# Six graph layers on one core: passes of 256 columns gather each unit of edges once into a ring of 40 units, and the destination one-hots move to DRAM

## What was changed

Passes of 256 columns now have a ring of 40 units, filled with each of the 196 units once, in the order of the edges. The walk's steps look up the place of their unit and how many units must have landed, in small tables that the preparation computes. GpSimd waits for a unit's landing itself, two units later, and counts it in `landed`. The products go to a double buffer `parts` instead of back into the gathered rows. Passes of 512 columns keep their gathers. In all passes, the one-hots by node come from DRAM as bf16, one transfer of 128 x 1024 per group, instead of a ScalarE copy from bytes in SBUF; the first node phase writes them there.

```diff
+UNIT_RING = 40
+AHEAD = 2
...
+            v.tensor_scalar(need_i[:, :], unit_f[:, :], 1.0, None, ALU.add)
+            v.tensor_scalar(turn_f[:, :], unit_f[:, :], float(UNIT_RING), None, ALU.is_ge)
...
+            v.scalar_tensor_tensor(turn_f[:, :], turn_f[:, :], -float(UNIT_RING), unit_f[:, :], ALU.mult, ALU.add)
+            v.drain()
+            v.tensor_copy(at_i[:, :], turn_f[:, :]).then_inc(s_t, 1)
...
-                    v.tensor_scalar(sb["onehot_T"][:, bass.ds(g * GE, GE)], dst_bcast[:, p, :], sb["lane"][:, 0:1],
+                    v.tensor_scalar(of_nodes[:, p, :], dst_bcast[:, p, :], sb["lane"][:, 0:1],
                                     None, ALU.is_equal).then_inc(st["oh_used"].sem, 1)
...
+                    act.wait_ge(*st["oh_used"].at(g + 1))
+                    act.dma_start(io["onehot_T"][bass.ds(g * P, P), :], of_nodes[:, p, :]).then_inc(
+                        st[f"oh_out{p}"].sem, 16)
...
+    by_unit = not wide
...
-        rows = [tmp(f"rows{r}", [P, GROUP, CW]) for r in range(ring)]
+        if by_unit:
+            units = tmp("units", [P, UNIT_RING * UROW])
+            parts = tmp("parts", [P, 2, GROUP, CW])
+            last_maxima = tmp("last_maxima", [P, 2, R8])
+        else:
+            rows = [tmp(f"rows{r}", [P, GROUP, CW]) for r in range(ring)]
...
-        onehot_T = tmp("onehot_T", [P, GROUP, P], BF16)
+        onehot_T = tmp("onehot_T", [P, 2, GROUP, P], BF16)
...
+        def units_of(kind, g):
+            _, got = nc.values_load_multi_w_load_instructions(
+                sb["unit_at"][0:1, bass.ds(g * GROUP_UNITS, GROUP_UNITS)], engines=(kind,), min_val=0,
+                max_val=UNIT_RING - 1, skip_runtime_bounds_check_because="a unit's place is a remainder")
+            return [units[:, bass.ds(place * UROW, UROW)].rearrange("p (j c) -> p j c", c=L.row) for place in got]
+
+        def units_needed(eng, g):
+            return eng.value_load(sb["unit_need"][0:1, bass.ds(g * GROUP_UNITS + GROUP_UNITS - 1, 1)], min_val=1,
+                                  max_val=UNITS)
...
+                sp.wait_ge(*st["er_ps"].at(g - 1))
+                sp.dma_start(onehot_T[:, p, :, :].rearrange("p s e -> p (s e)"),
+                             io["onehot_T"][bass.ds(g * P, P), :]).then_inc(st[f"turned{p}"].sem, 16)
...
+            def landed(k):
+                pool.wait_ge(*st[f"rows{k % ring}"].at(16 * UNIT * (k // ring + 1)))
+                pool.sem_inc(st["landed"].sem, 1)
+
+            if by_unit:
+                for k in range(UNITS):
+                    free = k - UNIT_RING + BLOCKS - 1
+                    if free >= 0:
+                        pool.wait_ge(*st["message_act"].at(len(act_steps) * (free // GROUP_UNITS + 1)))
+                        if dve_steps:
+                            pool.wait_ge(*st["message"].at(len(dve_steps) * (free // GROUP_UNITS + 1)))
+                    pool.sem_inc(st["gathering"].sem, 1)
+                    if k >= AHEAD:
+                        landed(k - AHEAD)
+                    for j in range(UNIT):
+                        at = (k % UNIT_RING) * UROW + j * L.row
+                        gather(units[:, at:at + L.row], sb["src_by_tile"][:, UNIT * k + j:UNIT * k + j + 1],
+                               st[f"rows{k % ring}"].sem)
+                for k in range(UNITS - AHEAD, UNITS):
+                    landed(k)
...
+                from_units = units_of(mybir.EngineType.DVE, g)
+                dve.wait_ge(*st["landed"].at(units_needed(v, g)))
+                for k, unit in enumerate(from_units):
+                    tiles = slice(k * UNIT, (k + 1) * UNIT)
+                    if L.edge_term:
+                        m = v.tensor_tensor(el[:, p, tiles], unit[:, :, F],
+                                            sb["edge_term"][:, bass.ds(g * GROUP + k * UNIT, UNIT)], ALU.add)
+                    else:
+                        m = v.tensor_copy(by_tile(el[:, p, 0:R8])[:, tiles, :], unit[:, :, F:F + H])
+                m.then_inc(st["el"].sem, 1)
...
+                if by_unit and dve_steps:
+                    from_units = units_of(mybir.EngineType.DVE, u)
...
-                        v.tensor_tensor(per_head(R[:, s, 0:F], H), per_head(R[:, s, 0:F], H),
+                        row = from_units[s // UNIT][:, s % UNIT, 0:F] if by_unit else R[:, s, 0:F]
+                        v.tensor_tensor(per_head(R[:, s, 0:F], H), per_head(row, H),
...
-                if copied:
-                    pe.wait_ge(*st["el"].at(g + 1))
-                else:
-                    pe.wait_ge(*st[f"rows{r}"].at(16 * GROUP * (c.turn(ahead) + 1)))
-                nc.tensor.transpose(ps_el_turned, el[:, p, :] if copied else rows[r][:, :, F], ident[:, :]).then_inc(
-                    st["el_ps"].sem, 1)
+                pe.wait_ge(*st["el"].at(g + 1))
+                nc.tensor.transpose(ps_el_turned, el[:, p, :], ident[:, :]).then_inc(st["el_ps"].sem, 1)
...
-            def turned(g):
-                act.wait_ge(*st["er_ps"].at(g))
-                nc.scalar.activation(onehot_T[:, :, :].rearrange("p s e -> p (s e)"),
-                                     sb["onehot_T"][:, bass.ds(g * GE, GE)], ACT.Copy).then_inc(
-                                         st["turned_sb"].sem, 1)
...
                     act.wait_ge(*st["diff"].at(g))
+                    if by_unit:
+                        act.wait_ge(*st["summed"].at(GROUP_UNITS * (u - 1)))
+                        if L.self_loop:
+                            nc.scalar.activation(R[:, :, F + H:F + 2 * H], by_tile(last_maxima[:, q, :]), ACT.Copy)
+                        from_units = units_of(mybir.EngineType.Activation, u)
...
+                        row = from_units[s // UNIT][:, s % UNIT, :] if by_unit else R[:, s, :]
                         for h in range(H):
-                            m = nc.scalar.activation(R[:, s, h * D:(h + 1) * D], R[:, s, h * D:(h + 1) * D],
+                            m = nc.scalar.activation(R[:, s, h * D:(h + 1) * D], row[:, h * D:(h + 1) * D],
                                                      ACT.Copy, scale=R[:, s, F + h:F + h + 1])
```

More of the change, by code:

```diff
@@ L168, in prepare @@
         block_i = tmp("block_i", [P, WALK_ROWS], I32)
+        turn_f = tmp("unit_turn", [P, WALK_ROWS])
+        past = tmp("unit_past", [P, WALK_ROWS])
+        at_i = tmp("unit_at_i", [P, WALK_ROWS], I32)
+        need_i = tmp("unit_need_i", [P, WALK_ROWS], I32)
         src_rows = tmp("src_rows", [P, WALK_ROWS, UE], I32)
@@ L230, in _ @@
             act.dma_start(sb["block_of"][0:1, :], io["walk_block"][0:WALK].unsqueeze(0)).then_inc(s_bi, 16)
+            act.wait_ge(s_t, 3)
+            with nc.allow_non_contiguous_dma(reason="one number per unit"):
+                for name, numbers in (("walk_unit_at", at_i), ("walk_unit_need", need_i)):
+                    act.dma_start(io[name].rearrange("(k p) -> p k", p=P), numbers[:, :]).then_inc(s_b, 16)
+            act.wait_ge(s_b, 48)
+            for name in ("unit_at", "unit_need"):
+                act.dma_start(sb[name][0:1, :], io["walk_" + name][0:WALK].unsqueeze(0)).then_inc(s_bi, 16)
             act.wait_ge(s_g[1], 16 * WALK_ROWS)
@@ L254, in _ @@
             act.wait_ge(s_pen, 16 * (1 + WALK_ROWS))
-            act.wait_ge(s_bi, 16)
+            act.wait_ge(s_bi, 48)
         @blk.gpsimd
@@ L273, in _ @@
             v = nc.vector
-            dve.wait_ge(s_in, 128)
+            dve.wait_ge(s_in, 144)
             v.tensor_scalar(last[:, :], last[:, :], 7, None, ALU.arith_shift_right)
@@ L289, in _ @@
             v.tensor_scalar(block_f[:, :], block_f[:, :], float(P), None, ALU.mult)
+            v.tensor_scalar(need_i[:, :], unit_f[:, :], 1.0, None, ALU.add)
+            v.tensor_scalar(turn_f[:, :], unit_f[:, :], float(UNIT_RING), None, ALU.is_ge)
+            v.drain()
+            for turn in range(2, -(-UNITS // UNIT_RING)):
+                v.tensor_scalar(past[:, :], unit_f[:, :], float(turn * UNIT_RING), None, ALU.is_ge)
+                v.drain()
+                v.tensor_tensor(turn_f[:, :], turn_f[:, :], past[:, :], ALU.add)
+                v.drain()
+            v.scalar_tensor_tensor(turn_f[:, :], turn_f[:, :], -float(UNIT_RING), unit_f[:, :], ALU.mult, ALU.add)
+            v.drain()
+            v.tensor_copy(at_i[:, :], turn_f[:, :]).then_inc(s_t, 1)
             dve.wait_ge(s_att, 16)
@@ L355, in _ @@
         def _(pe):
-            pe.wait_ge(s_in, 128)
+            pe.wait_ge(s_in, 144)
             for n, rows in enumerate((src_f, dst_f, ends, starts, ea_rows)):
@@ L460, in node_phase @@
             flat = tmp("onehot_bytes", [P, 2, GROUP, P], U8)
+            of_nodes = tmp("onehot_nodes", [P, 2, GE], BF16)
         split = min(512, L.proj) if L else 0
@@ L846, in _ @@
                 for p in range(2):
-                    act.wait_ge(*st[f"oh_out{p}"].at(16 * ((GROUPS + 1 - p) // 2)))
+                    act.wait_ge(*st[f"oh_out{p}"].at(32 * ((GROUPS + 1 - p) // 2)))
         if L:
```

(98 more changed lines are left out.)

22 lines of the change are left out of this document (10 added, 12 removed).

## The computation

```python
feat = (x @ W).reshape(n, H, D)
el, er = einsum('nhd,hd->nh', feat, attn_l), einsum('nhd,hd->nh', feat, attn_r)
e = leaky_relu(el[src] + er[dst], slope)
m = segment_max(e, dst, num_segments=n)
ex = exp(e - m[dst])
alpha = ex / segment_sum(ex, dst, num_segments=n)[dst]
out = segment_sum(alpha[:, :, None] * feat[src], dst, num_segments=n)
```

## Where the time went without the edit

| | before |
|---|---|
| median of 3 runs | 4338.7 us (4336.8 to 4340.15) |
| the profiled execution | 4343.25 us, its span 4341.5 us |
| busy, share of the span | PE 80%, DVE 65%, POOL 61%, ACT 58% |
| gathers of the passes (L993) | 2640, 947 ns each |
| mean granted TensorE clock | 0.815 |
| moved by DMA | 650.25 MB |

### Profiler output for the unedited kernel

One profiled execution on the slowest core, in us unless ns is written; L12 is line 12 of the kernel. 1 busy time (PEld: TensorE's weight loads), 2 busy tenths in 40 slices (PEclk: granted clock), 3 DMA queues, 4 the chain that ended last, 5 costly groups with the idle time before them and its releaser, 6 DMA issues. The chain is left out here.

```text
span 4341.5 us, 78141 instructions
## 1 busy us (share of the span) xinstructions
PE 3484.2 (80%) x15162; PEld 2494.2 (57%) x15163; DVE 2829.3 (65%) x9332; ACT 2534.0 (58%) x7613; POOL 2629.4 (61%) x2900
## 2 busy tenths in 40 slices
PE   0458989668999986889876989865999995689994
PEld 0236666436777765666654666643777774456663
DVE  7867777777888874444444455566778788454445
ACT  0147777438999974555534555533788872355552
POOL 0267777347777715777735777734777760577772
PEclk9977777778999996776787677777999998677766
DMA  4754444347777723444455444446777763444444
GB/s 169 218 149 127 128 128 128 90 148 223 218 218 218 219 81 105 120 119 120 120 134 145 118 120 119 119 118 198 223 221 221 220 193 84 107 120 120 119 119 130
DMA packets 330843, 650.25 MB, mean 150 GB/s; under 512 B 70969, under 2 KB 199322, under 8 KB 330202
## 3 DMA queue, kind: packets, MB, share of 16 engines
q0 software_dynamic: 155168, 467.51, 39.2%
q1 hardware_dynamic: 165344, 172.72, 13.4%
q10 hardware_dynamic: 10202, 8.69, 0.6%
HBM read 590.86 MB, written 57.78 MB: 149 GB/s over the span
## 5 line engine op out<-in xcount | busy, mean ns | idle before, releaser
L993 POOL DMA_INDIRECT e_rows<-dram_rows_table,src_of x2640 | 2499.0, 947 | 1158.4 <-issue 721.3
L1217 PE MATMUL e_ps_sum<-e_rows,e_onehot 128*128 128x260 f32 (+3 forms) x7040 | 2290.1, 468 | 44.2 <-DVE acc L1115 34.4
L1217 PEld LDWEIGHTS e_ps_sum<-e_rows,e_onehot 128*128 128x128 f32 x7040 | 1473.1, 226 | 326.5 <-issue 66.6
L1296 ACT ACTIVATE e_rows<-e_rows 128x64 f32<-128x64 f32 (+3 forms) x5500 | 1611.2, 378 | 0.2
L1264 ACT ACTIVATE e_onehot_T<-onehot_nodes 128x1024 bf16 (+1 forms) x330 | 348.0, 1054 | 1018.3 <-PE e_ps_logits L1187 965.7
L1115 DVE TENSOR_TENSOR acc<-acc,e_ps_sum 128x520 f32 (+3 forms) x1320 | 672.2, 509 | 268.4 <-PE e_ps_sum L1217 127.0
L1033 DVE TENSOR_TENSOR_SCAN e_ps_logits<-e_pens,e_ps_logits 8x128 f32<-8x128 bf16 (+2 forms) x330 | 138.0, 418 | 442.0 <-PE e_ps_logits L1177 439.7
L1303 ACT ACTIVATE e_onehot<-e_bytes_in 128x1024 f32<-128x1024 uint8 x330 | 345.4, 1047 | 44.3 <-PE e_ps_sum L1217 44.3
L1095 DVE TENSOR_TENSOR e_rows<-e_rows,e_ps_weights 128x512 f32<-128x512 f32 (+1 forms) x660 | 343.6, 556 | 0.0
L872 PE MATMUL n_ps_proj<-n_wx,n_hT 128*128 128x258 f32 (+5 forms) x1100 | 329.8, 445 | 0.0
L859 PE MATMUL n_ps_hT<-ident,n_h 128*128 128x128 f32 x400 | 85.2, 320 | 277.5 <-DVE n_h L562 210.2
(11 more groups left out here) (162 smaller groups left out, 3429.7 us busy)
## 6 DMA issues: line engine op xcount, KB each, us to landing
e_rows<-dram_rows_table,src_of POOLq DMA_INDIRECT x2640
e_bytes_in<-dram_onehot SPq DMA_DIRECT2D x330, 128.0 KB
e_pens<-dram_pen SPq DMA_DIRECT2D x1265, 8.0 KB
n_dst_bcast<-dram_dst_local SPq DMA_DIRECT2D x55, 256.0 KB, 3.9
ea_in<-in_edge_attr SPq DMA_DIRECT2D x4, 3136.0 KB, 10.9
dram_rows_table<-n_tb SPq DMA_DIRECT2D x75, 128.5 KB, 2.8
dram_x_mid<-n_x_out SPq DMA_DIRECT2D x75, 128.0 KB, 2.3
n_in_x<-dram_x_mid SPq DMA_DIRECT2D x75, 128.0 KB, 2.6
```

Of the source, the lines that this page charges most:

```text
L993: nc.gpsimd.indirect_dma_start(out=rows[r][:, s, 0:L.row], out_offset=None, in_=io[f"rows{n}"][:, :], in_offset=bass.IndirectOffsetOnAxis( ...
L1217: mm = nc.tensor.matmul(ps_sum[k % sum_bufs][:, 512 * h:512 * h + HALF], onehot[:, q, s, :], rows[r][:, s, HALF * h:HALF * (h + 1)], start ...
L1296: m = nc.scalar.activation(R[:, s, h * D:(h + 1) * D], R[:, s, h * D:(h + 1) * D], ACT.Copy, scale=R[:, s, F + h:F + h + 1])
```

## On the chip

Run time went up by 4.0%.

The changed kernel takes 4511.2 us (median of 4 runs, 4509.7 to 4515.5), before 4337.8: a ratio of 1.040, 95% interval 1.038 to 1.042. It is 173 us slower, where 143 us faster was forecast.

What follows compares the result with a forecast made beforehand. The prediction took GpSimd's gathers to bound the 256-column passes, with the PE and VectorE chain close behind. From 4338.7 us it took 144 (narrow passes) and 10 (wide passes), added 10 (first node phase): 4195 us, between 4100 and 4295.

Steps and rivals of the forecast that it cites:

- The gathers set the pace before: 256-column passes: GpSimd's 440 gathers at 1.25 us take 550 us a pass, 10.0 us per group of eight.
- At most 60 us less a pass: 256-column passes: 392 gathers instead of 440, 490 us a pass; at most 240 us less in all, not all expected.
- The chain from group to group would lengthen "a little": 256-column passes: register loads, small VectorE reads, later landings and a ScalarE wait lengthen the PE-VectorE chain; estimate 9.35 us a group.
- 36 us less a pass: 256-column passes: saving estimated at 9.35 us a group, 144 us less in four passes.
- ScalarE's wait for free products: 256-column passes: ScalarE's new wait for free parts, listed among what lengthens the group chain; no separate size given.
- The first node phase: Storing 14.4 MB more of one-hots in about 140 us, with DMA engines busy 0.69, adds an estimated 10 us.
- The wide passes: Two 512-column passes: lose a 1.06 us ScalarE copy per group, gain a 256 KB read; 10 us less in both.
- The way to a slower kernel that the forecast named: Narrow passes: register loads, ScalarE's wait, late landings make groups 10.2 us; with node phase, about 4390 us; slower chance 0.09.

## Afterwards

### Why the prediction was wrong

The main cause is a new step on the path from one group of eight tiles to the next: reads at the end of VectorE's slot. In the passes of 256 columns VectorE now loads places and a landing count into registers and copies the source logits out of the ring in four pieces, after the last exponent of its slot. The next group's scan of the logits cannot start until TensorE has turned those copies. On average of pass 3 it takes 1.28 us to the first copy and 0.67 us more to the turn. The two layers with one head and no term per edge had no such copy before, and a group whose rows had landed went from the last exponent to the next scan in 1.31 us; now such a group takes 2.45. Groups take 10.3, 10.9 and 10.2 us on average in passes 3, 4 and 6 and 11.2 in pass 1 (the first three of a pass left out), against 10.0 before.

Two runs moved these reads. With them ahead of the exponents on VectorE, and nothing else changed, the four passes took 2281 us instead of 2424 and the kernel 4359.5 us instead of 4511.2. With the reads done by ScalarE in passes 1, 3 and 6, these three took 580, 540 and 544 us instead of 638, 586 and 585, 144 us less, and the kernel 4344.7 us; pass 4, where only the place of ScalarE's other register loads changed, took 603 instead of 616.

The step shows in the groups in two ways. In pass 3 the quickest groups grew from 8.3 to 9.3 us. And 21 of 54 groups, measured from scan to scan, took over 11 us, where 11 had before. All 21 ran at a granted clock of 0.50 to 0.51, the level of 1.2 GHz, and in one of them TensorE was busy 11.47 of 11.83 us. With the reads moved, in either way, one group over 11 us was left. The groups under 10.5 us took 9.46 us on average, and with the reads moved 9.64 (on VectorE) and 9.33 (on ScalarE), so what the moves gave back in this pass came mainly from the slow groups. That the place of the reads costs the time is shown; why with it so many groups run at the lower clock is not.

The steps of the forecast, one by one:

- **The gathers set the pace before: right.** With the ring of units taken out again, these passes went back to 570 to 577 us, the time of 440 gathers and a tail. Even with late reads from fixed places added to the kernel before, the passes kept 10.0 us a group (10.15 in pass 1), and pass 3 still waited for gathers.
- **At most 60 us less a pass by 392 gathers at 1.25 us: 15 to 32 us of it came on GpSimd, none in the time of the passes.** The gathers took 1.32 us each, for GpSimd also waits for landings and places (21.9 and 17.4 us of 400), and the last was issued 15 to 32 us earlier than before.
- **The chain from group to group would lengthen "a little", to 9.35 us a group: this step failed.** Groups took 10.2 to 11.2 us, 0.9 to 1.9 us more than forecast, and 36 us less a pass became 11 to 63 us more. The list of what the change adds was complete, but no price stood beside it, and the forecast did not ask where in the slot the additions fall: behind the last exponent, where in passes 3 and 6 only TensorE's turn had stood before the next scan. It called the chain closely behind the gathers; VectorE's 94.1 us of waits for the turn, 2.4 us a group where 1.17 us were enough when the rows had landed, show slack between the two, which the new step used up. The forecast also left out that TensorE's clock could change: in pass 3 the quick kind of group took 9.3 to 9.9 us, near the 9.35, and the kind at 0.50 took 11.0 to 12.1. With the reads off VectorE pass 3 is 32 us shorter than before, so the 36 us were a fair price for the rest of the ring.
- **ScalarE's wait for free products was named as a burden, and is none.** It idled 222 us of 400 there; with four buffers it idled 211 us for the exponents instead, and the kernel took 4503.7 us.
- **The first node phase: right in kind, four times too small.** 42 us, not 10. VectorE waited 61.3 us for the 256 KB stores, which two buffers could not cover, where it had waited 5.4 us for stores before; its one-hots by node became quicker (480 ns instead of 749, 55 times), which paid 15 us of it. Four buffers brought 23 us back, and the kernel took 4480.7 us. One-hots alone, without the ring, made the kernel 35 us slower (4371.4 us).
- **The wide passes: 4 us less, not 10.** Without ScalarE's copy they hardly moved, so it was not what mainly held them.

The way to a slower kernel that the forecast named, a longer chain of register loads, late landings and ScalarE's wait at 10.2 us a group, is in part what happened: the register loads did it, not ScalarE's wait, and no run shows a share of the landings in it. It was also larger: 4511 us, not 4390.

What stays open is how the place of the reads acts on TensorE's clock, and so how the loss divides between the longer step and the clock. Over 400 us the clock was 0.71 in pass 3 and 0.61 in pass 4, before 0.70 and 0.72; with the reads on ScalarE pass 3 had 0.79, and pass 4, where they stayed on VectorE, 0.63. So the mean clock of pass 3 was as before, but lower than with the reads moved. No run parted the step from the clock. That the fourth pass loses most of the passes with one head is explained in part: there the four reads also add the term per edge, and the step takes 1.43 us to the first read and 0.92 us to the turn, against 1.29 and 0.68 in the third over the whole pass.

### What to carry to other kernels

When a change frees an engine that sets the pace, the next limit is the chain between iterations, and whatever the change adds should be placed on that chain before it is summed as engine time: here a step of two microseconds at its end, about one of them new in the quickest groups, cost more than 48 gathers a pass saved. The longest wait in a profile need not matter; ask what would start sooner if it were gone (here nothing). And a read that needs registers belongs on an engine that idles, or early in the slot, where later work covers it.

### What the runs showed of the hardware

Reading a small table into registers and using them as addresses is dear beside small operations. In the groups where VectorE waited for nothing else, it idled on average 1.06 us in pass 1, 1.26 us in pass 3 and 1.40 us in pass 4 before four reads of about 0.2 us each. These are its register loads over 400 us of pass 3 (shortest, median and longest in ns):

```profile
L1007 DVEq TENSOR_LOAD <-unit_at x39: 340/344/354, 1826.8 to 2218.1; - x39
...
L1014 DVEq TENSOR_LOAD <-unit_need x39: 312/315/321, 1827.3 to 2218.5; - x39
```

So the two loads, of four registers and of one, make about half of the stretch (in one group 0.66 of 1.31 us from the first load to the first copy). The rest is register arithmetic, checks and the gaps between these. With one register load and reads from fixed places, in the kernel before, VectorE idled 0.61 us in pass 1.

The Trainium skill, in "DMA: Bandwidth & Descriptors", section "Latency and other measured facts", gives a floor of about 600 ns for a tensor load. It does not say from where to where. The loads from SBUF into registers, which the trace records as TENSOR_LOAD, do not agree with it: they took 344 and 315 ns on VectorE, and the measurement decides.

In pass 3 the group of 11.83 us had a granted clock of 0.50 and one next to it, of 9.28 us, 0.94: 37 matmuls in each kept TensorE busy 11.47 us in the one and 7.43 us in the other. In the group of 9.35 us ahead of the slow one TensorE had been busy 7.79 us, at 0.87.
